# An expert layer that sorts its rows by expert on the chip: 42 row tiles with one expert each, scattered and gathered by indirect DMA

**Profiler page.** One profiled execution on the slowest core, in us unless ns is written; L12 is line 12 of the kernel. 1 busy time (PEld: TensorE's weight loads), 2 busy tenths in 40 slices (PEclk: granted clock), 3 DMA queues, 4 the chain that ended last, 5 costly groups with the idle time before them and its releaser, 6 DMA issues. The chain is left out here.

```text
span 2683.3 us, 41831 instructions
## 1 busy us (share of the span) xinstructions
PE 2514.9 (94%) x16188; PEld 1678.6 (63%) x16188; DVE 1519.5 (57%) x3150; ACT 1383.8 (52%) x2874; POOL 335.1 (12%) x628
## 2 busy tenths in 40 slices
PE   6899999999999999999986999999999999989999
PEld 4576676766767667676664666666666666644444
DVE  6464555655546555465555756757567575655332
ACT  5554545545546454464544756757567575621000
POOL 2103003030030300302102010101101011020000
PEclk9899999999999999999997999999999999989999
DMA  6100010000100001001201110101101011020001
GB/s 168 45 24 31 15 47 21 24 30 15 47 21 24 31 15 47 17 6 47 77 1 51 48 54 0 53 7 47 53 0 53 4 50 44 9 88 32 32 0 55
DMA packets 46016, 96.01 MB, mean 36 GB/s; under 512 B 7728, under 2 KB 13872, under 8 KB 43848
## 3 DMA queue, kind: packets, MB, share of 16 engines
q1 hardware_dynamic: 40152, 92.60, 10.7%
q10 hardware_dynamic: 5744, 1.61, 0.3%
HBM read 70.90 MB, written 23.30 MB: 35 GB/s over the span
## 5 line engine op out<-in xcount | busy, mean ns | idle before, releaser
L764 DVE CUSTOM_DVE_ANT_0 L_slots<-ps_ring,L_negmask 112x750 f32<-112x750 f32 x512 | 480.1, 939 | 339.8 <-PE ps_ring L412 335.7
L629 ACT ACTIVATE L_slots<-L_slots,L_mins 112x750 f32<-112x750 f32 x512 | 471.1, 920 | 157.8 <-DVE L_mins L764 155.5
L423 PE MATMUL ps_tr<-ident,L_slots 112*125 112x112 f32 x3072 | 423.7, 274 | 2.1 <-ACT L_slots L629 2.0
L423 PEld LDWEIGHTS ps_tr<-ident,L_slots 112*125 112x125 f32 x3072 | 399.2, 189 | 35.9 <-issue 11.7
L411 PE MATMUL ps_ring<-L_k_parts,L_qhi 128*112 128x375 f16 x1024 | 354.6, 348 | 51.7 <-issue 31.0
L437 PE MATMUL ps_pv<-L_ptm,L_v 125*64 125x224 f32 (+1 forms) x3072 | 374.4, 365 | 0.1
L588 ACT ACTIVATE L_qhi<-L_q 64x224 f16<-64x224 f32 (+1 forms) x512 | 198.3, 387 | 311.7 <-DVE L_q L686 306.9
L412 PE MATMUL ps_ring<-L_k_parts,L_qlo 128*112 128x375 f16 x1024 | 336.9, 329 | 0.0
L621 ACT ACTIVATE L_ptm<-ps_tr 125x336 f32<-125x336 f32 x512 | 228.5, 446 | 192.8 <-PE ps_tr L423 191.0
L703 DVE SCALAR_TENSOR_TENSOR L_k_parts<-ps_ring,L_bk,L_k_parts 64x375 f16<-64x375 f32 x384 | 233.7, 609 | 153.1 <-ACT L_k_parts L609 147.7
L776 DVE COPY L_ptm<-ps_tr 125x336 f32<-125x336 f32 x512 | 257.4, 503 | 39.0 <-PE ps_tr L423 38.9
(11 more groups left out here) (170 smaller groups left out, 3920.0 us busy)
## 6 DMA issues: line engine op xcount, KB each, us to landing
ctx_parts<-L_ptm SPq DMA_DIRECT2D x8, 1500.0 KB, 5.7
L_cT<-ctx_parts SPq DMA_DIRECT2D x8, 1500.0 KB, 9.3
L_k_parts<-in_ctx_dram SPq DMA_DIRECT2D x24, 448.0 KB
arena<-_ffn_expert_weights_dram SPq DMA_DIRECT2D x8, 1024.0 KB, 6.7
x_after<-L_xr SPq DMA_DIRECT2D x16, 448.0 KB, 3.1
L_mask_int<-in_mask_BxSxS_if_dram SPq DMA_DIRECT2D x8, 656.2 KB, 10.5
L_xq<-in_x_dram SPq DMA_DIRECT2D x8, 448.0 KB, 5.1
L_xr<-in_x_dram SPq DMA_DIRECT2D x8, 448.0 KB, 4.4
```

Source lines behind the costliest of these rows:

```text
L423: last = nc.tensor.transpose(ps_tr[0:MP, half, t * ST:(t + 1) * ST], slot(u)[:, m * MP:(m + 1) * MP], ident[0:ST, 0:ST])
L629: nc.scalar.activation(slot(u), slot(u), ACT.Exp, bias=mins[:, u:u + 1], scale=-1.0, accum_out=sums[:, tile_of(u, G), head_of(u, G):head_o ...
L764: nc.vector.tensor_tensor_reduce(out=slot(u).rearrange("p (c n) -> p c n", c=2), in0=ps_ring[0:ST, 2 * (u % 2):2 * (u % 2) + 2, 0:MC], in1 ...
```

**Old kernel.**

| what | value |
|---|---|
| time, median of 3 (lowest to highest) | 2689.41 us (2685.39 to 2693.18) |
| the profiled execution: its own time, its span | 2685.01 us, 2683.3 us |
| TensorE busy | 2514.9 us (94%) |
| VectorE busy | 1519.5 us (57%) |
| ScalarE busy | 1383.8 us (52%) |
| GpSimd busy | 335.1 us (12%) |
| mean granted TensorE clock | 0.97 |
| first ScalarE work of the expert layer | at 2349.47 us |

**Task.**

```python
logits = x @ router_w.T                                   # x: the layernorm of the rows, 1792 x 512
probs = jax.nn.softmax(logits, axis=-1)                   # 1792 x 8
topk_vals, topk_idx = jax.lax.top_k(probs, 2)
topk_w = topk_vals / (topk_vals.sum(-1, keepdims=True) + 1e-06)
expert_out = jnp.einsum('nh,eho->eno', x, expert_weights) # 8 experts of 512 x 512
combined = ...                                            # the two chosen experts' rows
remap_bias = ...                                          # the two chosen probabilities
out = ((combined + remap_bias) * weights).sum(axis=0)
# and then x = x + tanh(g_ffn[1]) * out
```

**Modification.** A row now goes only to the two experts that it chose. The rows are worked on in two halves of 7 tiles. When the router has run for a half, small matmuls count how many rows chose each expert and give each row its rank among them; VectorE turns that into a place in a list sorted by expert, in which each expert begins on a new tile of 128. Each half has room for 21 such slots (SLOT_TILES), 42 in all. GpSimd scatters the normalised rows of each tile by two indirect DMAs (one for each choice) into the list in HBM. Each slot is then loaded, transposed, split, and multiplied with one expert, whose number TensorE reads from SBUF into a register, which gives the address of the weights. ScalarE copies the product out, SyncE stores it to a second list in HBM, and GpSimd gathers the two rows of each token by two indirect DMAs for each tile; VectorE adds them with their weights. The lists are filled with zeros in the last batch of the attention before. All eight experts' weights are held in SBUF, split before the first slot. The `-` lines of the former layer are left out but for a few.

```diff
+SLOT_TILES = TT + NE - 1
...
+        sorted_x = [nc.dram_tensor(f"sorted_x{h}", (SLOT_TILES * P, D), F32, kind="Internal").ap() for h in range(2)]
...
+                            sp.wait_ge(s["zeros_made"], 1)
+                            for j in range(2 * SLOT_TILES):
+                                h, i = divmod(j, SLOT_TILES)
+                                sp.dma_start(shared["sorted_x"][h][i * P:(i + 1) * P, :], zero_rows(arena))\
+                                  .then_inc(s["rows_zeroed"], 16)
...
+                        sp.wait_ge(s["next_loaded"], 64)
+                        if not first:
+                            sp.wait_ge(s["rows_zeroed"], 16 * 2 * SLOT_TILES)
...
+                        nc.gpsimd.memset(zero_rows(shared["arena"]), 0.0).then_inc(s["zeros_made"], 1)
...
+    HT = TT // 2
+    SLOTS = SLOT_TILES
+    NSLOT = 2 * SLOTS
+    YR, XR, GR, TR = 4, 4, 4, 3
...
-                    sp.wait_ge(s["w_lo_done"], 2)
-                    for e, loaded in enumerate(("stage_even", "stage_odd")):
...
+                def store_y(n):
+                    h, i = divmod(n, SLOTS)
+                    sp.wait_ge(s["y_saved"], n + 1)
+                    sp.dma_start(sorted_y[h][i * P:(i + 1) * P, :], y[:, n % YR, :])\
+                      .then_inc(s[f"y_stored{n % YR}"], 16)
+                for c in range(4):
+                    tiles = slice(chunks[c], chunks[c + 1])
+                    sp.dma_start(acc[:, tiles, :], x_tiles[:, tiles, :]).then_inc(s[f"x_loaded{c}"], 16)
+                for n in range(NSLOT):
+                    h, i = divmod(n, SLOTS)
+                    if i == 0:
+                        sp.wait_ge(s["w_lo_done"], NE)
+                        sp.wait_ge(s[f"scattered{h}"], 16 * 2 * HT)
+                    if n >= XR:
+                        sp.wait_ge(s["tr_ready"], TT + n - XR + 1)
+                    sp.dma_start(xg[:, n % XR, :], sorted_x[h][i * P:(i + 1) * P, :])\
+                      .then_inc(s[f"xg_loaded{n % XR}"], 16)
+                    if n > XR:
+                        store_y(n - XR - 1)
+                for n in range(NSLOT - XR - 1, NSLOT):
+                    store_y(n)
+                for t in range(TT):
+                    sp.wait_ge(s["both_added"], t + 1)
+                    sp.dma_start(out_tiles[:, t, :], acc[:, t, :]).then_inc(s["stored"], 16)
+                sp.wait_ge(s["stored"], 16 * TT)
...
+                def scatter(t):
+                    h, j = divmod(t, HT)
+                    pool.wait_ge(s["spots_ready"], h + 1)
+                    for i in range(2):
+                        nc.gpsimd.indirect_dma_start(sorted_x[h][:, :],
+                                                     bass.IndirectOffsetOnAxis(ap=spot_at[:, h, j, i:i + 1], axis=0),
+                                                     xn[:, t, :], None).then_inc(s[f"scattered{h}"], 16)
+                def gather(t):
+                    h, j = divmod(t, HT)
+                    if j == 0:
+                        for r, count in enumerate(y_stores((h + 1) * SLOTS)):
+                            pool.wait_ge(s[f"y_stored{r}"], count)
+                    if t >= GR:
+                        pool.wait_ge(s["both_added"], t - GR + 1)
+                    for i in range(2):
+                        nc.gpsimd.indirect_dma_start(g[:, t % GR, i, :], None, sorted_y[h][:, :],
+                                                     bass.IndirectOffsetOnAxis(ap=spot_at[:, h, j, i:i + 1], axis=0))\
+                          .then_inc(s[f"gathered{t % GR}"], 16)
...
+                for t in range(4, HT):
+                    deviation(t)
+                for t in range(HT):
+                    scatter(t)
+                for t in range(HT, TT):
+                    deviation(t)
+                for t in range(HT, TT):
+                    scatter(t)
+                for t in range(TT):
+                    gather(t)
...
+                def ranks(h):
+                    pe.wait_ge(s["chosen_ready"], h + 1)
+                    pe.wait_ge(s["made"], 8)
+                    o = ps_pv[:, 1, (h + 1) * 128:(h + 1) * 128 + (HT + 1) * NE].rearrange("p (t e) -> p t e", e=NE)
+                    nc.tensor.matmul(o, ones[:, :], chosen[:, h, HT:HT + 1, :].broadcast_to([P, HT + 1, NE]), start=True,
+                                     stop=True)
+                    for t in range(HT):
+                        same = chosen[:, h, t:t + 1, :].broadcast_to([P, HT - t, NE])
+                        nc.tensor.matmul(o[:, t + 1:HT + 1, :], ones[:, :], same, start=False, stop=True,
+                                         skip_group_check=True)
+                    last = nc.tensor.matmul(o, before[:, :], chosen[:, h, :, :], start=False, stop=True,
+                                            skip_group_check=True)
+                    last.then_inc(s["ranks_ready"], 1)
...
+                def expert_product(n, e):
+                    o = ps_ring[:, n % 4, :]
+                    part = xT[:, (TT + n) % TR, :, :]
+                    x_hi, x_lo = part[:, 0:KT, :], part[:, KT:2 * KT, :]
+                    pe.wait_ge(s["lo_done"], TT + n + 1)
+                    if n >= 4:
+                        pe.wait_ge(s["y_saved"], n - 3)
+                    for k in range(KT):
+                        hi, lo = (x[:, bass.ds(e, 1), k, :].rearrange("p o n -> p (o n)") for x in (w_hi, w_lo))
+                        nc.tensor.matmul(o, x_hi[:, k, :], hi, start=(k == 0), stop=False)
+                        nc.tensor.matmul(o, x_hi[:, k, :], lo, start=False, stop=False)
+                        last = nc.tensor.matmul(o, x_lo[:, k, :], hi, start=False, stop=(k == KT - 1))
+                    last.then_inc(s["used"], 1)
...
+                ranks(0)
+                for t in range(HT, TT + 1):
+                    if t < TT:
+                        transposes(t)
+                    if t > HT:
+                        router_logits(t - 1)
+                pe.wait_ge(s["w_lo_done"], NE)
+                for n in range(NSLOT + 1):
+                    if n < NSLOT:
+                        transposes(TT + n)
+                    if n == RANKS_AT:
+                        ranks(1)
+                    if n >= 1:
+                        h, i = divmod(n - 1, SLOTS)
+                        if i == 0:
+                            pe.wait_ge(s["picks_ready"], h + 1)
+                        e = pe.value_load(pick[0:1, h, i:i + 1], min_val=0, max_val=NE - 1)
+                        expert_product(n - 1, e)
...
+                exponential(0)
+                for e in range(3, NE):
+                    split_high(e)
+                for q in range(HT, TT):
+                    row_high(q)
+                for m in range(NSLOT + 2):
+                    if m < NSLOT:
+                        row_high(TT + m)
+                    if m == EXP_AT:
+                        exponential(1)
+                    n = m - 2
+                    if n < 0:
+                        continue
+                    act.wait_ge(s["used"], TT + n + 1)
+                    if n >= YR:
+                        act.wait_ge(s[f"y_stored{n % YR}"], 16 * (n // YR))
+                    nc.scalar.activation(y[:, n % YR, :], ps_ring[:, n % 4, :], ACT.Copy).then_inc(s["y_saved"], 1)
...
+                    dve.wait_ge(s["ranks_ready"], h + 1)
+                    done(nc.vector.tensor_tensor(fills[:, :, :], counts.unsqueeze(2).broadcast_to([P, NE, HT]),
+                                                 tile_edge[:, :].unsqueeze(1).broadcast_to([P, NE, HT]), ALU.is_gt))
+                    done(nc.vector.tensor_reduce(tiles_of[:, :], fills[:, :, :], AX.X, ALU.add))
+                    done(nc.vector.tensor_tensor(pairs[:, :, :], lower[:, :, :],
+                                                 tiles_of[:, :].unsqueeze(1).broadcast_to([P, NE, NE]), ALU.mult))
+                    done(nc.vector.tensor_reduce(base[:, :], pairs[:, :, :], AX.X, ALU.add))
+                    done(nc.vector.tensor_tensor(end[:, :], base[:, :], tiles_of[:, :], ALU.add))
+                    done(nc.vector.scalar_tensor_tensor(out=place[:, :, :],
+                                                        in0=base[:, :].unsqueeze(1).broadcast_to([P, HT, NE]),
+                                                        scalar=float(P), in1=within, op0=ALU.mult, op1=ALU.add))
+                    done(nc.vector.tensor_tensor(spots[:, :, :, :], hot[:, ts, :, :],
+                                                 place[:, :, :].unsqueeze(2).broadcast_to([P, HT, 2, NE]), ALU.mult))
+                    done(nc.vector.tensor_reduce(spot[:, :, :], spots[:, :, :, :], AX.X, ALU.add))
+                    nc.vector.tensor_copy(spot_at[:, h, :, :], spot[:, :, :]).then_inc(s["spots_ready"], 1)
+                    done(nc.vector.tensor_tensor(past[:, :, :], slot_no[:, :].unsqueeze(2).broadcast_to([P, SLOTS, NE]),
```

(206 more changed lines are left out.)

273 lines of the change are left out of this document (117 added, 156 removed).

**Predicted.** TensorE was taken to bound the expert layer, the last 334 us; the changed layer was to be 80 + 143 + 36 = 259 us, 75 less, giving 2615 us, range 2570 to 2672.

**Outcome.** The kernel now needs 3.5% less time.

The changed kernel takes 2594.01 us (median of 4 executions, 2589.66 to 2598.1) against 2687.4 us of the kernel before (4 executions, 2684.39 to 2693.18): a ratio of 0.965, 95% interval 0.9622 to 0.9678. That is 93.4 us less. The profiled execution has a span of 2588.3 us.

A forecast was written before the change was run, and what follows sets the result against it.

The forecast's parts named there:

- 70 x 2.66 = 186 us: Expert layer: 112 products at 2.66 us are worth 298 us, 42 are worth 112, so 186 us go.
- Slots, 3.4 us each, 143 us: Expert layer's 42 slots: product, four transposes (at most 0.67 us) and an unpriced register read with computed addresses, 3.4 us each.
- Before the first slot, 80 us forecast: Layer's front: loading to transposing about 30 us, routing about 12.5, scatters 17, other half's normalising some 20; together 80.
- Fourteen scatters: Before the first slot: 14 scatters by GpSimd at a guessed 1.2 us each, 17 us.
- The other half's normalising: Before the first slot: it stands behind the scatters in GpSimd's order, some 20 us.
- The 30 us put down for loading, normalising and transposing: Before the first slot: loading, normalising and transposing seven tiles takes about 30 us.
- After the last slot, 36 us forecast: Layer's end: 20 gathers in series, 24 us, plus about 12 us for store, landing and last output.
- 20 gathers in series: After the last slot: only four tiles can be gathered ahead, so 20 gathers stand in series, 24 us.
- The 12 us put down for the store, the landing and the last output: After the last slot: store, landing and last output take about 12 us beside the gathers.
- The zero fill of 11 MB: Last attention batch: 42 stores of 0.26 MB need about 31 us of 73.7 us, before the residual is wanted: hidden.
- The strongest way to end slower: Indirect DMAs cost 3 us, 61 us more; register load stalls 0.8 us a slot, 34 us; near 2709 us; slower 0.08.

**Why the prediction was right, and which term was off.**

**What made the kernel faster is that 70 of 112 products are gone.** A product is one tile of 128 rows with one expert. With just 42 products kept in the old kernel, and no sorting, the expert layer was 148.5 us long instead of 333.9: 185.4 us for 70 products. The prediction took 70 x 2.66 = 186 us for it from the distance of two weight splits in the loop. That step was right because TensorE bounded the loop (busy for 72.1 of 74 us in the loop's middle, from 2464 to 2538 us), and it bounds the slots too: with every slot's matmuls issued twice a slot went from 3.03 to 5.61 us, which is the matmuls' own time (12 more at 0.2155 us).

**About half of it comes back, mostly as steps in series.** The changed layer is 239.1 us, 90.6 us over the same 42 products unsorted. For 76.3 us before its first slot (a tile of sorted rows with one expert) TensorE is busy for only about 23 us, and for 32.5 us after the last one not at all. The prediction made the layer 259 us. Its three terms:

- *Slots, 3.4 us each, 143 us: this is the term that was mis-sized.* A slot takes 3.03 us, and 42 of them with the start at the low clock 130.2 us, 13 us less. The prediction set aside time for reading the expert's number into a register and for computed addresses, for which it had no measured price. They cost nothing that can be seen: the transposes follow the last matmul by 0.21 us, the ordinary distance, and 0.44 us later the next product begins. The product itself was put at 2.66 us and takes 12 x 0.2155 = 2.59. Why the register load doesn't show is open; a fixed expert number was not tried.
- *Before the first slot, 80 us forecast, 76.3 measured: 28.4 to the first routing step, 11.2 of routing, 23.0 of scatters, 13.8 of the other half.* Two errors of 6 us offset one another, by luck. Fourteen scatters were put at 1.2 us, 17 us; their steady pace is 1.27 us, but they took 23.0 us (2388.75 to 2411.78), because five of them lasted 1.9 to 2.5 us while VectorE made the low parts of the weights. With that work taken off VectorE all but the first took 0.96 us and the slots ended 4.8 us earlier into the layer (one trace of each; the kernel's time, which varies by more, did not show it). The other half's normalising, put at 20 us, took 13.8 us. And the rows arrived late: VectorE's statistics of the second tile began 10.4 us into the layer, because 4 MB of weights were loaded beside them; with these loads issued later they began after 5.9 us, but the layer shrank by only 1.7 us. The 30 us put down for loading, normalising and transposing held all the same: routing began at 2377.6 us, 28.4 us in.
- *After the last slot, 36 us forecast, 32.5 measured.* The forecast counted 20 gathers in series at 1.2 us; there are 20, from 2553.63 to 2579.6 us, 26 us. They began 2.1 us before the last product's end, since the first four tiles were added to the output as soon as VectorE had no more rows to split, so 23.8 us of them stand behind it. The 12 us put down for the store, the landing and the last output came to 8.7: the first six of these gathers fetch rows of the first half, and the last products are stored meanwhile.

The zero fill of 11 MB was forecast as 31 us of transfer, hidden under the attention. Its stores took 34.4 us to issue, and hidden they are: the last two stores of the attention part are 87.99 us apart with it and without it. The time forecast, 2615 us, was 21 us above the 2594.01 measured: 20 us too much in the layer, 13 of it in the slots.

The Trainium skill, *SBUF — State Buffer*, section "Who interferes with whom", says that VectorE and GpSimd share a pair of ports, and that a VectorE instruction with two SBUF inputs contends with a GpSimd instruction that reads SBUF. The trace agrees: the weight split reads two tensors from SBUF and the scatter its row numbers, and scatters that began within a split took 1.89 to 2.49 us instead of 0.96. VectorE's statistics of the rows ahead of it, with one input, left the scatters at 0.96, and so did the split for a scatter that had begun before it and reached 0.3 us into it.

The Trainium skill, *SBUF — State Buffer*, in the same section, also says that a DMA held up by a VectorE instruction was one whose descriptors GpSimd makes. The scatters are such DMAs (the trace has them as software_dynamic), so this fits. Whether the ports or something else that both engines use is the cause, these runs don't separate.

The strongest way to end slower, indirect DMAs of 3 us and a register load that stalls, did not come about: an indirect DMA costs GpSimd 1.27 us from start to start, and the five slow scatters 5.3 us more in all.

**What to carry to other kernels.**

Work left out on the engine that bounds a stage was worth its full price here, 2.65 us a product, but what makes it possible to leave it out (routing, scatter, gather) stands in series before and after, where nothing else covers it: price those stretches one by one, and take the busy engine's pace from starts, not from busy times, which overlap. An operand chosen by a register need not cost the matmul stream anything: here the seam between two slots has no time for it. TensorE ran at the lower clock through the whole thinly filled front of the layer and into the first product, and in one pair of traces that took back half of what was saved in front of it (1.4 of 2.8 us). The lists have a fixed length: 1792 rows with two experts each fill 28 tiles, and 42 slots are run so that each expert can begin on a new one. The 14 others cost 14 x 3.03 = 42 us, an estimate; a smaller number was not tried.

**What the hardware showed beyond that.**

- An indirect DMA of 128 rows of 2 KB holds GpSimd for 0.96 us and the next one starts 1.27 us after it, for scatters and gathers alike (gathers 0.95 and 1.25).
- Beside a VectorE operation of two SBUF inputs that lasts 2.3 us, a scatter takes 1.89 to 2.49 us and ends 0.83 us behind the end of the operation in which it began; beside the additions of 0.75 us some gathers take 1.1 to 1.2.
- TensorE's granted clock was 0.50 from the start of the layer (2349 us), after 5.6 us without work, through 23 us of nothing (2389 to 2412 us) and 14 us of transposes and small router matmuls, and came back 3 matmuls into the first full product; in the run with the later weight loads it came back after 9. At 0.50 the four transposes of a tile took 1.11 us, in the slots 0.60.
- Register-chosen weights: 12 matmuls and 4 transposes in 3.03 us, the sum of their own starts.
